# A graph layer on 8192 nodes: the projected features become the stationary operand, and masks of 512 rows move past them

## The chip, the cores and the metric

The kernel runs on one core of a Trainium2 chip. The metric is the time of one execution on the device in microseconds (us), as the median of several runs.

## What is computed

`x` is [8192, 256] in float32 and `adj` is [8192, 8192] in int32, with mostly zeros. The reference, cut to what matters, is:

```
h    = max(layernorm(x), 0)
mask = (adj > 0)
deg  = sum(mask, axis=1)
agg  = mask @ h / max(deg, 1)
out  = relu(concat(h @ W_self + b_self, agg @ W_nb + b_nb) @ W_comb + b_comb)
y    = x + out
```

The weights of the layer can be multiplied together ahead of time, so that `z = h @ (W_nb W_comb[256:])` is found first, and the large product is `mask @ z`. The part `h @ (W_self W_comb[:256])`, called `own`, needs no mask.

## The kernel before

**Blocks.** `adj` is cut into four blocks by halves of its rows and columns (A11, A12, A21, A22), and the large product is made with seven products of blocks in place of eight (M1 to M7). Each of the seven takes a sum or a difference of blocks of the mask (an operand, O1 to O7) and a sum or a difference of blocks of z. A mask is held as one byte per entry, which TensorE reads as an fp8 number; VectorE makes a sum of two masks with bitwise operations on words of four bytes. z is held as two fp16 numbers, a high one and a low one, so a tile of z is 128 partitions by 256 columns (128 high, 128 low).

**Ahead of the products (lines 598 to 602 and the loops of the other engines up to line 518).** 32 pairs of row tiles of x are loaded, normalised, transposed by TensorE (`turn`, L559) and projected (`project`, L577: 12 matmuls of 512 columns per pair). ScalarE empties PSUM into `kept` (`evict`, L464), SyncE stores `own` in the output tensor in HBM (`store_own`, L320), GpSimd makes the combinations of z (`combine`, L404 and L406), and ScalarE and VectorE write them to `t16` as high and low parts (L470, L701).

**The products (lines 604 to 642).** There are 32 row pairs with two halves of the contraction each, so 64 steps. A step multiplies seven operands, in the order M4, M3, M5, M2, M6, M7, M1 (`ORDER`). For each of the seven, `product` issues 16 matmuls: the stationary operand is a 128x128 tile of mask bytes, and a tile of z of 256 columns moves past it. In M2, M5, M4 and M3 a 257th column of constants gives the degrees. The results of a pair lie in PSUM with rows of the graph on partitions; a group of matmuls goes on for two steps.

**Feeding a step.** Each step needs four blocks of 1 MB of int32, one per entry of `stage` (`load_block`, L306 to L312, on SyncE's queue, in the order A12, A21, A22, A11). `stage` holds one step only: the next load of a block starts when the block has been turned into bytes. VectorE does that for A22 and A11 (`form`, L714, straight into the operands O4 and O3), ScalarE for A12 and A21 (`form`, L478, into `plain`, which holds two steps). Then VectorE makes the other five operands (`difference`: L729, L732 and L735) in one of two sets of operands.

**After each pair.** When the products of a pair are done, ScalarE copies parts of PSUM (L529, L533), and VectorE merges, takes the reciprocal of two degrees per partition (L751), multiplies by it as a scalar per partition, adds `own` and x, and SyncE stores 256 KB. These pieces of VectorE's work stand between its calls of `form`, from line 913 on. The order of the work on each engine is the order of the program; nothing is reordered.

## Time and profile before

| | us |
|---|---|
| median of 3 runs | 909.89 (909.89 to 910.0) |
| the profiled execution | 910.26 |
| its span, first to last instruction | 908.4 |
| TensorE busy in matmuls | 894.4 (98%) |
| VectorE busy | 638.1 (70%) |
| ScalarE busy | 379.6 (42%) |
| moved by DMA | 312.76 MB, 344 GB/s over the span |

The span is read in three stretches: the projections up to about 117 us, the products from there to about 904 us, and the end. A busy time is a sum over instructions, and on an engine that overlaps one instruction with the next, the distance from one start to the next start tells more than the duration of one.

### The profile page before, as it was taken

To read this page: it belongs to the slowest core of one execution; us is meant where nothing else is said; L and a number is where in the kernel's file an instruction comes from. 1 tells how busy PE (TensorE), PEld (TensorE's weight loads), DVE (VectorE), ACT (ScalarE), POOL (GpSimd) and SP (SyncE) were. 2 spreads that over 40 slices of the span, in tenths; PEclk is the share of its full clock that TensorE was granted. 3 is DMA by queue.
4 is the path that set the end of the run, shared out by engine and by line. 5 is a ranking of instruction groups with operands and counts; after the bars stand their busy time and mean duration, and the time that the engine had idled before them with its cause. 6 is when DMAs were issued, how large, how long until landed. Compare 5 with 4: busy or idle time off the path is not lost. (4 is left out here: it accounts for less than half of the span.)

```text
span 908.4 us, 18518 instructions
## 1 busy us (share of the span) xinstructions
PE 894.4 (98%) x7726; PEld 755.3 (83%) x7726; DVE 638.1 (70%) x1238; ACT 379.6 (42%) x325; POOL 93.6 (10%) x122
## 2 busy tenths in 40 slices
PE   7999899999999999999999999999999999999997
PEld 5555488888888888888888888888888888888886
DVE  5999866777676666667776676666666677667763
ACT  3999853333333333333333333333333333333320
POOL 3888830000000000000000000000000000000000
PEclk9999999999999999999999999999999999999999
DMA  6586779999999999999999999999999999999940
GB/s 214 174 287 235 267 249 417 398 409 405 377 378 374 377 385 380 382 379 371 366 376 373 365 376 367 379 374 389 374 391 359 380 376 368 375 371 371 372 198 13
DMA packets 61506, 312.76 MB, mean 344 GB/s; under 512 B 6896, under 2 KB 8304, under 8 KB 28656
## 3 DMA queue, kind: packets, MB, share of 16 engines
q1 hardware_dynamic: 60880, 311.06, 87.9%
q8 instruction: 61, 1.00, 0.4%
q10 hardware_dynamic: 544, 0.52, 0.2%
q14 instruction: 21, 0.17, 0.1%
HBM read 294.78 MB, written 16.78 MB: 343 GB/s over the span
## 5 line engine op out<-in xcount | busy, mean ns | idle before, releaser
L635 PE MATMUL banks<-t,operands 128*128 128x257 f16 x7168 | 786.2, 272 | 0.1
L635 PEld LDWEIGHTS banks<-t,operands 128*128 128x128 fp8e4 x7168 | 695.3, 97 | 91.1 <-issue 0.3
L478 ACT ACTIVATE plain<-stage,few 128x2048 uint8<-128x2048 int32 x128 | 256.1, 2002 | 312.7 <-DMA stage<-in_adj_dram 311.4
L714 DVE TENSOR_SCALAR operands<-stage 128x2048 uint8<-128x2048 int32 x128 | 156.6, 1230 | 33.7 <-DMA stage<-in_adj_dram 33.6
L729 DVE TENSOR_TENSOR operands<-plain,operands 128x1024 uint32<-128x1024 uint32 x64 | 78.5, 1226 | 73.2 <-PE banks L635 67.3
L745 DVE TENSOR_TENSOR work<-banks,work 128x512 f32<-128x512 f32 x32 | 22.1, 692 | 134.2 <-ACT work L529 134.2
L577 PE MATMUL banks<-t,xh 128*128 128x512 f16 x384 | 87.6, 379 | 1.0 <-DVE xh L695 1.0
L732 DVE TENSOR_TENSOR operands<-plain,operands 128x1024 uint32<-128x1024 uint32 x64 | 78.2, 1222 | 0.0
L577 PEld LDWEIGHTS banks<-t,xh 128*128 128x128 f16 x384 | 37.5, 98 | 40.1 <-DVE xh L695 1.2
L529 ACT ACTIVATE work<-banks 128x516 f32<-128x516 f32 x32 | 19.2, 600 | 99.8 <-PE banks L635 99.8
L533 ACT ACTIVATE work<-banks 128x256 f32<-128x256 f32 x31 | 11.9, 383 | 82.1 <-PE banks L635 82.1
L735 DVE SCALAR_TENSOR_TENSOR operands<-operands 128x512 uint32<-128x512 uint32 x64 | 44.1, 688 | 0.0
L695 DVE SCALAR_TENSOR_TENSOR xh<-banks,xh 128x512 f16<-128x512 f32 x32 | 21.9, 684 | 5.8 <-ACT xh L455 5.7
L701 DVE TENSOR_TENSOR t<-operands,t 128x896 f16<-128x896 f32 x22 | 24.5, 1115 | 1.7 <-ACT t L470 1.6
L651 DVE BATCH_NORM_STATS2 few<-t 128x6 f32<-128x256 f32 x60 | 21.9, 411 | 4.6 <-DMA t<-in_x_dram 4.6
L464 ACT ACTIVATE operands<-banks 128x1024 f32<-128x1024 f32 x22 | 22.6, 1025 | 5.7 <-PE banks L577 2.8
L559 PEld LDWEIGHTS banks<-ident,t 128*128 128x128 f32 x120 | 14.3, 141 | 12.7 <-ACT t L448 4.7
L406 POOL TENSOR_TENSOR operands<-operands 128x256 f32<-128x256 f32 x22 | 24.6, 1119 | 1.7
L559 PE MATMUL banks<-ident,t 128*128 128x128 f32 x120 | 18.3, 275 | 5.3 <-DVE xh L695 1.8
L470 ACT ACTIVATE t<-operands 128x896 f16<-128x896 f32 x22 | 20.8, 948 | 3.1 <-POOL operands L406 3.1
L448 ACT ACTIVATE t<-t,few 128x256 f32<-128x256 f32 x30 | 17.8, 601 | 10.1 <-DVE few L683 10.1
L772 DVE SCALAR_TENSOR_TENSOR own<-own,c_row 128x512 f32<-128x512 f32 x32 | 21.9, 684 | 0.0
(78 smaller groups left out, 360.1 us busy)
## 6 DMA issues: line engine op xcount, KB each, us to landing
stage<-in_adj_dram SPq DMA_DIRECT2D x256, 1024.0 KB, 9.2
xh<-in_x_dram SPq DMA_DIRECT2D x32, 256.0 KB, 8.6
own<-out_dram SPq DMA_DIRECT2D x32, 256.0 KB, 10.0
out_dram<-xh SPq DMA_DIRECT2D x31, 256.0 KB, 5.7
t<-in_x_dram SPq DMA_DIRECT2D x30, 256.0 KB, 4.6
out_dram<-operands SPq DMA_DIRECT2D x22, 256.0 KB, 2.5
out_dram<-work SPq DMA_DIRECT2D x10, 256.0 KB, 2.2
plain<-in_x_dram SPq DMA_DIRECT2D x2, 256.0 KB, 5.4
```

Source lines behind the costliest of these rows:

```text
L406: pool.tensor_tensor(z[:, 5:7, :], z[:, 0:4:3, :], z[:, 4:5, :].to_broadcast([P, 2, P]), ALU.add).then_inc(combined, 1)
L464: act.activation(kept[j % RING][:, 0:4 * D].rearrange("p (a t w) -> p t a w", a=2, t=2), pair_ps[j % RING][:, :, :].rearrange("p t (a w) - ...
L478: act.activation(plain[:, i % 2, b - A12, :].bitcast(U8), stage[:, b, :], ACT.Sigmoid, bias=steep, scale=STEEP, saturate=False).then_inc(f ...
L559: mm = pe.transpose(turn_ps[j % 2][:, at:at + P], x_tile(j, t)[:, half * P:(half + 1) * P], ident[:, :])
L577: mm = pe.matmul(pair_ps[j % RING][:, t, :].rearrange("p (a n) -> p a n", a=2), h_t[:, j % RING, i, t, half, :], w12[:, w, half, :].rearra ...
L635: mm = pe.matmul(banks[:, n, 0:width], bytes_of[:, k, :], t16[:, KQ * h + k, SLOT[n], 0:width], start=(h == 0 and k == 0), stop=(h == 1 an ...
L701: dve.tensor_tensor(t16[:, j, :, P:D], kept_z(j), t16[:, j, :, 0:P], ALU.subtract).then_inc(t_low, 1)
L714: dve.tensor_scalar(operand(i, o).bitcast(U8), stage[:, b, :], 0.0, float(MINUS_ONE_BYTE), ALU.is_gt, ALU.mult).then_inc(formed_v, 1)
L729: dve.tensor_tensor(slots[i % 2][:, 0:2, :], plain[:, i % 2, :, :], twice(a11), ALU.bitwise_xor).then_inc(operand_ready, 1)
L732: dve.tensor_tensor(slots[i % 2][:, 2:4, :], plain[:, i % 2, :, :], twice(a22), ALU.bitwise_xor).then_inc(operand_ready, 1)
L735: dve.scalar_tensor_tensor(operand(i, O1), a22, SIGN_OFF, a11, ALU.bitwise_and, ALU.bitwise_xor).then_inc(operand_ready, 1)
L745: dve.tensor_tensor(prod_a[:, :, 0:P], banks[:, M2:M2 + 4, 0:P], prod_a[:, :, 0:P], ALU.add).then_inc(merged_a, 1)
```

## The change

The seven products stay, and so does the order M4, M3, M5, M2, M6, M7, M1. What is turned round is which operand is stationary.

- **Products.** The rows of the mask are now taken 512 at a time: 8 rounds of 8 steps (`ROUNDS`, `PARTS`), each step with 4 tiles of 128 in the contraction. For each of these tiles the high and the low 128 columns of z are stationary in turn, and 512 bytes of masks per partition move past them. The results have features on partitions and 512 rows of the graph in a bank, and a group of matmuls goes on for 8 steps. There is no 257th column any more.
- **Degrees.** VectorE counts the mask bytes: in each step five more instructions of `prepare` (`absolute`, `joined`, `quartered`, `halved`, and the sum into `total`). Once in a round ScalarE turns `total` into fp16 (`cast_total`), TensorE adds it up over partitions with a matrix of ones, twice (`spread_total`, into bank 7), VectorE takes both results (`hold_degree`) and the reciprocal of 128x1024 numbers (`invert`).
- **Feeding a step.** `plain` now holds one step in place of two, so ScalarE's `form` of step i waits until `prepare(i - 1)` has used it (`joined`). SyncE's queue carries the loads of adj alone; `own`, x and the results go on ScalarE's queue, 1 MB each per round in place of 256 KB per pair. The first step's A12 and A21 are formed by VectorE.
- **End of a round.** ScalarE copies the banks of M4 and M3, and VectorE takes the others as they are done (`take_outer`, `take_inner`), in step 7 of the round; `hold_degree` and `invert` follow in the next step, `add_to_own` in the one after it, and `add_x` two steps later.
- **Projections.** `own` is now made with features on partitions: 24 matmuls of 256 columns per pair in place of 12 of 512. The pieces that made the row of biases and the columns of constants are gone.
- **The last two steps** are interleaved so that M4, M3, M5 and M2 are done first; the end works on pieces of 512 and then 256 columns.

The core of the diff:

```diff
-        plain = sb("plain", [P, 2, 2, WORDS], U32)
+        plain = sb("plain", [P, 2, WORDS], U32)
+        counts = sb("counts", [P, 2, WORDS], U32)
...
             def load_block(i, b):
...
                     if b in (A22, A11):
                         sp.wait_ge(formed_v, 2 * (i - 1) + 1 + (b == A11))
+                    elif i == 1:
+                        sp.wait_ge(formed_p, 1 + (b == A21))
                     else:
-                        sp.wait_ge(formed_s, 2 * (i - 1) + 1 + (b == A21))
+                        sp.wait_ge(formed_s, 2 * (i - 2) + 1 + (b == A21))
...
             def form(i, b):
                 act.wait_ge(stage_full[b], (i + 1) * DONE)
-                if i >= 2:
-                    act.wait_ge(operand_ready, 3 * (i - 2) + 2)
+                act.wait_ge(operand_ready, 3 * (i - 1) + 2)
+                act.wait_ge(joined, i)
...
+            for s in range(STEPS):
+                r, part = divmod(s, PARTS)
+                if part == PARTS - 1 and r < ROUNDS - 1:
+                    copy(r, M4)
+                    copy(r, M3)
+                if s + 2 < STEPS:
+                    form_both(s + 2)
+                if r == 0 and part == 2:
+                    load_own(0)
+                if part == PARTS - 2:
+                    cast_total(r)
+                if part == 2 and r > 0:
+                    load_again(r - 1)
+                    rectify(r - 1, 0)
+                    rectify(r - 1, 1)
+                if part == 4 and r > 0:
+                    store(r - 1)
+                    load_own(r)
...
-                for k in range(KQ):
-                    mm = pe.matmul(banks[:, n, 0:width], bytes_of[:, k, :], t16[:, KQ * h + k, SLOT[n], 0:width],
-                                   start=(h == 0 and k == 0), stop=(h == 1 and k == KQ - 1))
+                for k in range(K_TILES):
+                    for low in range(2):
+                        mm = pe.matmul(banks[:, n, :], t16[:, K_TILES * part + k, SLOT[n], low * P:(low + 1) * P],
+                                       bytes_of[:, k, :], start=(part == 0 and k == 0 and low == 0),
+                                       stop=(part == PARTS - 1 and k == K_TILES - 1 and low == 1))
...
+            def spread_total(r, t):
+                if t == 1:
+                    pe.wait_ge(deg_held, 2 * r + 1)
+                elif r > 0:
+                    pe.wait_ge(deg_held, 2 * r)
+                pe.wait_ge(ones_set, 1)
+                pe.wait_ge(total_cast, r + 1)
+                pe.matmul(banks[:, SPREAD, :], ones[:, :], total_16[:, t, :], start=True, stop=True).then_inc(spread, 1)
...
+            for s in range(STEPS - 2):
+                r, part = divmod(s, PARTS)
+                for at, n in enumerate(ORDER):
+                    product(r, part, n)
+                    if part == PARTS - 1 and at == 1:
+                        spread_total(r, 0)
+                    if part == 0 and r > 0 and at == 3:
+                        spread_total(r - 1, 1)
...
+            def prepare(i):
+                dve.wait_ge(formed_v, 2 * (i + 1))
...
+                dve.tensor_scalar(counts[:, :, :], operands[:, i % 2, PLACE_OF[O3]:PLACE_OF[O3] + 2, :], SIGN_OFF, None,
+                                  ALU.bitwise_and).then_inc(absolute, 1)
+                if i >= 2:
+                    dve.wait_ge(product_done, 7 * (i - 1))
...
+                    dve.wait_ge(formed_s, 2 * i)
+                dve.tensor_tensor(operands[:, i % 2, 0:2, :], plain[:, :, :], twice(a11), ALU.bitwise_xor
+                                  ).then_inc(operand_ready, 1)
+                dve.tensor_tensor(operands[:, i % 2, 2:4, :], plain[:, :, :], twice(a22), ALU.bitwise_xor
+                                  ).then_inc(operand_ready, 1)
+                dve.wait_ge(absolute, i + 1)
+                dve.tensor_tensor(counts_2, counts_2, plain_2, ALU.add).then_inc(joined, 1)
+                dve.scalar_tensor_tensor(operand(i, O1), a22, SIGN_OFF, a11, ALU.bitwise_and, ALU.bitwise_xor
+                                         ).then_inc(operand_ready, 1)
+                dve.wait_ge(joined, i + 1)
+                dve.tensor_tensor(counts_2[:, :, 0:2, :], counts_2[:, :, 0:2, :], counts_2[:, :, 2:4, :], ALU.add
+                                  ).then_inc(quartered, 1)
...
+            def invert(r):
+                dve.wait_ge(deg_held, 2 * (r + 1))
+                dve.reciprocal(rdeg, rdeg).then_inc(rdeg_ready, 1)
...
+            for s in range(STEPS - 2):
+                r, part = divmod(s, PARTS)
+                base = {n: 7 * s + at + 1 for at, n in enumerate(ORDER)}
+                prepare(s + 1)
+                form(s + 2, A22)
+                form(s + 2, A11)
+                if part == PARTS - 1:
+                    hold_degree(r, 0)
+                    take_outer(r, base)
+                    take_inner(r, base)
+                if part == 0 and r > 0:
+                    hold_degree(r - 1, 1)
+                    invert(r - 1)
+                if part == 1 and r > 0:
+                    add_to_own(r - 1)
+                if part == 3 and r > 0:
+                    add_x(r - 1)
+            prepare(STEPS - 1)
```

`counts_2` and `plain_2` are views of the words as 16-bit numbers, 2048 per partition. `take_outer` is four and `take_inner` is four instructions on 128x512 from PSUM; `hold_degree` is one of that shape; `add_to_own` is four instructions on 128x1024 in float32, and `add_x` is one on 128x2048.

## Rows read from the trace of the kernel before

**Rows 1.** The page: busy time by engine, and slices of the span.
```profile
PE 894.4 (98%) x7726; PEld 755.3 (83%) x7726; DVE 638.1 (70%) x1238; ACT 379.6 (42%) x325; POOL 93.6 (10%) x122
PEclk9999999999999999999999999999999999999999
```

**Rows 2.** Stretches: length, busy by engine (instructions), TensorE's clock, DMA share, GB/s.
```profile
140.00:160.00 20.00, 20.00 (x185) 17.67 (x184) 12.58 (x21) 6.57 (x5) 0.00 (x0) 1.00 1.02 416
160.00:200.00 40.00, 39.91 (x365) 35.10 (x363) 30.69 (x63) 17.65 (x12) 0.00 (x0) 1.00 1.01 404
...
400.00:600.00 200.00, 200.00 (x1826) 176.94 (x1824) 138.37 (x260) 73.86 (x50) 0.00 (x0) 1.00 0.96 375
```

**Rows 3.** TensorE's timeline, end of the projections, start and end of the products.
```profile
106.52 2.75 PE L577 MATMUL banks<-t,xh 128*128 128x512 f16 x12
...
109.54 7.93 PE L577 MATMUL banks<-t,xh 128*128 128x512 f16 x36
...
117.31 4.89 PE L635 MATMUL banks<-t,operands 128*128 128x257 f16 x43
...
902.28 1.36 PE L635 MATMUL banks<-t,operands 128*128 128x256 f16 x11
```

**Rows 4.** Groups of TensorE: busy us, mean ns of one, idle before.
```profile
L635 PE MATMUL banks<-t,operands 128*128 128x257 f16 x7168 | 786.2, 272 | 0.1
L635 PEld LDWEIGHTS banks<-t,operands 128*128 128x128 fp8e4 x7168 | 695.3, 97 | 91.1 <-issue 0.3
...
L577 PEld LDWEIGHTS banks<-t,xh 128*128 128x128 f16 x384 | 37.5, 98 | 40.1 <-DVE xh L695 1.2
```

**Rows 5.** VectorE's timeline: start, duration, line; a pair's end and a step.
```profile
506.12 0.69 DVE L745 TENSOR_TENSOR work<-banks,work 128x512 f32<-128x512 f32 x1 [4.11 <-ACT work L529]
506.73 0.15 DVE L746 TENSOR_TENSOR few<-work 128x2 f32<-128x2 f32 x1
...
514.38 1.22 DVE L729 TENSOR_TENSOR operands<-plain,operands 128x1024 uint32<-128x1024 uint32 x1
...
515.52 1.22 DVE L732 TENSOR_TENSOR operands<-plain,operands 128x1024 uint32<-128x1024 uint32 x1
516.65 0.68 DVE L735 SCALAR_TENSOR_TENSOR operands<-operands 128x512 uint32<-128x512 uint32 x1
517.26 1.22 DVE L714 TENSOR_SCALAR operands<-stage 128x2048 uint8<-128x2048 int32 x1
```

**Rows 6.** Groups of VectorE and ScalarE: busy us, mean ns of one, idle before.
```profile
L478 ACT ACTIVATE plain<-stage,few 128x2048 uint8<-128x2048 int32 x128 | 256.1, 2002 | 312.7 <-DMA stage<-in_adj_dram 311.4 <-DVE operands L735 1.0
L464 ACT ACTIVATE operands<-banks 128x1024 f32<-128x1024 f32 x22 | 22.6, 1025 | 5.7 <-PE banks L577 2.8 <-DVE t L701 2.8
L529 ACT ACTIVATE work<-banks 128x516 f32<-128x516 f32 x32 | 19.2, 600 | 99.8 <-PE banks L635 99.8
L763 DVE TENSOR_TENSOR work<-banks,work 128x256 f32<-128x256 f32 x31 | 12.9, 416 | 0.0
L749 DVE TENSOR_SCALAR few<-few 128x2 f32<-128x2 f32 x32 | 5.4, 169 | 1.1
L751 DVE RECIPROCAL few<-few 128x2 f32<-128x2 f32 x32 | 5.3, 167 | 1.1
L746 DVE TENSOR_TENSOR few<-work 128x2 f32<-128x2 f32 x32 | 4.8, 152 | 0.0
```

**Rows 7.** The tile stage: its loads' time to landing, over the span.
```profile
DMA to landing us min/median/max: 4.8/9.2/10.6
```

**Rows 8.** Waits on SyncE's queue: us in total, times, longest.
```profile
SPq L312 <- DVE operands L714: 397.3, 120, 7.6
SPq L312 <- ACT plain L478: 169.8, 70, 4.6
```

**Rows 9.** The last instructions of VectorE and of SyncE's queue.
```profile
905.96 0.29 DVE L856 SCALAR_TENSOR_TENSOR xh<-own,xh 128x128 f32<-128x128 f32 x1
906.28 0.33 SPq L335 DMA_DIRECT2D out_dram<-xh  x1
```

More of the change, by code:

```diff
@@ new lines, in _, with rectify_end @@
+            r = ROUNDS - 1
+            act.wait_ge(formed_v, 2 * STEPS - 1)
+            act.dma_start(x_end, x_turned[r, :, :, :]).then_inc(x_again, DONE)
+            copy(r, M4)
+            copy(r, M3)
+            def rectify_end(b, at, count):
+                act.wait_ge(own_added, count)
+                act.activation(own[:, b, at], own[:, b, at], ACT.Relu, bias=c_col[:, b // 2:b // 2 + 1],
+                               scale=1.0 / Z_HELD).then_inc(relued, 1)
+            everything, low, high = slice(0, ROWS), slice(0, ROWS // 2), slice(ROWS // 2, ROWS)
@@ L547, in _ @@
+            rectify_end(1, everything, 2 * r + 1)
+            rectify_end(2, everything, 2 * r + 2)
+            act.wait_ge(x_added, r + 1)
+            act.dma_start(out[r, :, 1:3, :], x_end[:, 1:3, :]).then_inc(stored, DONE)
+            rectify_end(3, everything, 2 * r + 4)
+            rectify_end(0, low, 2 * r + 5)
+            rectify_end(0, high, 2 * r + 6)
         @block.tensor
@@ L859, in _, with add_x @@
+            def add_x(r):
+                dve.wait_ge(relued, 2 * (r + 1))
+                dve.wait_ge(x_again, (r + 1) * DONE)
+                dve.tensor_tensor(work, work, own, ALU.add).then_inc(x_added, 1)
             for p in range(2):
@@ new lines, in _ @@
+            prepare(STEPS - 1)
+            r = ROUNDS - 1
+            hold_degree(r, 0)
+            take_outer(r, {M5: LAST_BASE + 7, M2: LAST_BASE + 8})
+            hold_degree(r, 1)
+            invert(r)
+            dve.wait_ge(rdeg_ready, r + 1)
+            dve.wait_ge(m2_taken, 2 * r + 2)
+            dve.tensor_tensor(work[:, 0, :], work[:, 0, :], rdeg[:, 1, :], ALU.mult).then_inc(scaled, 1)
+            dve.wait_ge(m5_taken, 2 * r + 2)
+            dve.tensor_tensor(work[:, 3, :], work[:, 3, :], rdeg[:, 0, :], ALU.mult).then_inc(scaled, 1)
@@ new lines, in _ @@
+            dve.wait_ge(relued, 2 * r + 3)
+            dve.tensor_tensor(x_end[:, 3, :], x_end[:, 3, :], own[:, 3, :], ALU.add).then_inc(x_added, 1)
+            dve.wait_ge(product_done, LAST_BASE + 14)
+            dve.wait_ge(own_added, 2 * r + 3)
+            halves = slice(0, ROWS // 2), slice(ROWS // 2, ROWS)
+            for n, at in enumerate(halves):
+                dve.tensor_tensor(work[:, 2, at], banks[:, M7, at], rdeg[:, 0, at], ALU.mult).then_inc(m7_scaled, 1)
+            for n, at in enumerate(halves):
+                dve.wait_ge(m7_scaled, n + 1)
+                dve.tensor_tensor(own[:, 0, at], own[:, 0, at], work[:, 2, at], ALU.subtract).then_inc(own_added, 1)
@@ L940 @@
+            for n, at in enumerate(halves):
+                dve.wait_ge(relued, 2 * r + 4 + n)
+                dve.tensor_tensor(x_end[:, 0, at], x_end[:, 0, at], own[:, 0, at], ALU.add).then_inc(x_added, 1)
+_INS = ["x", "x_turned", "adj", "L0_gnn_W_self", "L0_gnn_W_nb", "L0_gnn_W_comb", "biases"]
 def kernel(**inputs):
```

575 lines of the change are left out of this document (254 added, 321 removed).

## Prediction

> **What bounds the kernel now.** I read the page first: TensorE is busy for 98% of the span, and its granted clock stands at full speed, the higher of its two levels (2.4 GHz), in every slice [rows 1]. A busy share alone does not say that an engine sets the time, so the groups come next: the 7168 matmuls of the products waited 0.1 us in all [rows 4]. The timeline then gives their pace. They run from 117.31 to 902.28 + 1.36 = 903.64, so 786.3 us, or 109.7 ns from start to start [rows 3]. So TensorE's stream sets the time before. What else is close to full is seen in the stretches: the DMA engines are at 0.96 in the middle of the span, at 375 GB/s [rows 2]; ScalarE's `form` waited 311.4 us for the blocks of adj [rows 6]; and SyncE's queue waited 397.3 and 169.8 us for a `form` to empty a block before it could load the next [rows 8]. These waits cost nothing as long as TensorE has its next operands, but they show that the feed has little room.
>
> **TensorE's stream.** The columns stay the same in number but for the 257th; the matmuls become half as many. The pace of 512 columns is in the trace: 36 of the projections lie between 109.54 and 117.31, so 215.8 ns each [rows 3]. 3584 of them take 773.4 us against 786.3: **-12.9**. Reading the bytes as moving operand and fp16 as stationary one is in no row in this combination; the loads of the two kinds of weights take 97 and 98 ns [rows 4], and both lie under a matmul, so I take no cost for it. The 16 `spread_total` are 16 x 0.216: **+3.5**. The projections become 24 matmuls of at most 109.7 ns in place of 12 of 215.8, 43 ns more for each of 32 pairs: **+1.4**. Ahead of the last pair VectorE now has five `form`s, before it had four and one xor, which takes as long; ScalarE has two fewer there (2.0 us each [rows 6]). So I leave the rest of the projections unchanged, with 1 us on either side.
>
> **The end.** When the last `spread_total` is issued, TensorE has 48 matmuls left, 10.4 us. VectorE has two takes and `hold_degree` (1.9), `invert` (1.2, below), twelve instructions on 512 columns (0.61 from start to start, as L735 to L714), one on 1024 (1.14, as L729 to L732) and six halves of 256 (0.42 each at most) [rows 5, 6], with some 1.2 us of waits for ScalarE between them: 15.2 us, so it ends 4.8 after TensorE. The store of 256 KB takes some 2.5 us more; before, the end took 908.4 - 903.64 = 4.8 in all (the last store, of 64 KB, was issued at 906.28 and took 2.1 [rows 9]). **+2.5.** The sum so far is -5.5: the profiled execution's 910.3 becomes 904.8. It stands 0.4 over the median, so **904.4** if TensorE still sets the time.
>
> **The feed.** One round is 56 x 8 x 0.2158 + 2 x 0.2158 = 97.1 us on TensorE. Against that:
> DMA moves 32 blocks of adj and three more of 1 MB (own, x, the result). A block of 1.0486 MB takes 2.52 us at 416 GB/s, and 2.68 at 375 / 0.96 = 391 [rows 2]; I take 2.60. 35 blocks are 91.0 (88.2 to 93.8).
> VectorE has per step two `form`s at 1.14, two xors at 1.14 and O1 at 0.61, 5.2 as before [rows 5]. New are `absolute`, `joined`, `quartered`, `halved` and the sum. No row has a two-input operation on halfwords. If they go by the word, as L714 makes 2048 results in the 1.14 in which L729 makes 1024, they take 0.6, 1.14, 0.6, 0.35 and 0.35; if by the element, as L729, 1.14, 2.2, 1.14, 0.61 and 0.61. The inputs of `joined` have as many bytes as those of L729, and L714 shows that one result per cycle is no limit of the engine, so I take the first: with 0.3 for two waits on itself, 8.5 a step (11.1 at the other end).
> ScalarE has 8 x 4.0 of `form`s a round, and besides two copies at 0.6, the cast and two rectifications on 1024 columns at about 1.0 and the issue of three DMAs [rows 6]: some 38 us, so it is far from full; SyncE's queue has the loads of adj alone and no longer waits for results.
> At the end of a round come `take_outer`, `take_inner` and `hold_degree`, nine at 0.61 (L745 to L746 [rows 5]), 5.5; then `hold_degree` and `invert`, then `add_to_own`, 4 x 1.14 = 4.6; later `add_x`, 2.2. `invert` is 1024 reciprocals. L751 takes 167 ns for two, and L749, an operation on one input, 169 [rows 6]: by that it goes as any other, 1.2 us. L746 takes 152; the 15 ns between them, if they are the price of two elements, make 7.7 us for 1024 and `invert` 8.9. I take 1.2, as L749 is the nearest in form. The Trainium skill (VectorE: DVE Perf Modes, First, the fixed hardware budget) has reciprocals made by an iterated divide with a repeat count of 8; by that `invert` would be an estimated 8.7 us, and the sum that of the second rival below. The trace's two-element rows don't decide it.
>
> Each of the two is below 97.1. But they can't overlap freely. A block is loaded only when its `form` has emptied its place; a load takes 4.8 us even at the least [rows 7]; `plain` has lost its second half, so A12 and A21 are formed only after `joined` of the step before; and SyncE issues A12, A21, A22, A11 in that order, so a place of VectorE's that is long empty waits behind ScalarE's. Without extras one turn of this circle, which serves every second step, is ScalarE's first `form` 2.0 [rows 6], four blocks 10.4, the latency 4.8 - 2.6 = 2.2, VectorE's second `form` 1.2, and 4.1 from `absolute` to the end of `joined`: 19.9 us, against 24.2 of two steps on TensorE. So plain steps keep up. At the end of a round, 5.5 + 1.8 + 4.6 = 11.9 us of VectorE's work stand between one step's `form`s and the next `prepare`, the four places stay full or wait for ScalarE, and DMA stands still. VectorE gains 10.4 - 8.5 = 1.9 a step on DMA, so two of these three steps give back 3.8: DMA idles between 8.1 and 11.9 us a round, and I take 10.0. A round of the feed is then 91.0 + 10.0 = 101.0, 3.9 more than TensorE's. The first round lives on what the projections left ready, and the last has no round behind it, so six rounds pay: **+23.4**. TensorE will wait for it at `spread_total`, which needs the count of the round's last step, and everything behind it in TensorE's queue waits too. That gives 904.4 + 23.4 = **927.8**, say 928. With the bounds of block and idle time the round is 96.3 to 105.7, the time 904 to 956. What I can't price is the clock: no row shows it after TensorE has waited several us.
>
> **Rivals.**
> *The feed keeps up (not slower; chance 0.26).* For it speaks that 96.3 is within the bounds, and that before the feed ran at 0.96 without a wait of TensorE's. It decides at 6.1 us of DMA idle per round at 2.60 a block, or 2.49 a block at 10.0 idle: below these TensorE sets the time, 904.4, within 899 to 908.
> *`invert` at 8.9 us (0.23).* VectorE's step after a round grows by 7.7, of which 1.9 is the lead that DMA would have had: 5.8 more of idle time in each of six rounds, 34.8, and 7.7 at the end: 928 + 42.5 = 970. Against it, L749.
> *Halfwords at one per cycle (0.11).* VectorE needs 11.1 a step and 8 x 11.1 + 14.1 = 102.9 a round, 5.8 more than TensorE; with no lead left to give back, up to 4 us of the loads' time come on top: 35 to 59 more, 939 to 963, say 950. On this the Trainium skill (VectorE: DVE Perf Modes, The perf-mode tier table) gives a two-input operation on 16-bit numbers twice the rate of one on float32, which is the price that I took; no row here shows it.
>
> **How the numbers follow.** The forecast has 0.40: 928, by itself within 912 to 945. The range leaves out about one in ten on either side: 902, inside the case where the feed keeps up, to 973, just above that of the slow `invert`. No change means within 0.2%, about what a measurement of this kernel can tell from none (1.8 us). Only the feed that keeps up is faster, less what of it ends above 908: 0.25. The strip of 1.8 us on either side of 909.9 lies at the low end of the forecast: 0.03. The rest is slower: 0.72.
>
> **What would show it.** In the profile after: products at 215.8 ns from start to start and full clock; waits of TensorE, one a round from the second on, before the first `spread_total`, released by ScalarE's cast, some 4 us each; DMA at rest for about 10 us a round just when VectorE takes the banks and scales; VectorE's `joined` near 1.2 us, `invert` near 1.2 us, and about 8.5 us of its time a step. The prediction is wrong if TensorE's idle time in the products stays under 5 us in all, if TensorE waits in plain steps too (then the circle of loads is longer than 19.9), or if `invert` is several us long.

## The result, and the profile after

The changed kernel takes **955.7 us** (median of 4 runs, 952.9 to 958.5) against 909.9 for the kernel before: 1.0504 times as long, 95% interval 1.0468 to 1.0539. The forecast was 928, within 902 to 973. The profiled execution took 957.25, with a span of 955.1. Lines of code below are those of the changed kernel, where `form` is L772 on VectorE and L440 on ScalarE, a product L665, `spread_total` L678, `cast_total` L501, `hold_degree` L829 and `invert` L833.

First the page, busy time by engine and TensorE's granted clock in 40 slices:

```profile
PE 898.8 (94%) x4550; PEld 451.2 (47%) x4550; DVE 796.3 (83%) x983; ACT 373.3 (39%) x303; POOL 91.5 (10%) x99
...
PEclk9999999999999999999998999999999999999988
```

Against [rows 1], VectorE is busy for 158 us more, and TensorE's share has fallen from 98% to 94%. Half as many matmuls of twice the length would have left it full; so something now makes it wait. The groups (busy us, mean ns of one, idle before) say where, and what the new instructions cost:

```profile
L665 PE MATMUL banks<-operands,t 128*128 128x512 fp8e4 x3584 | 787.2, 382 | 5.7 <-DVE arena L840 3.4 <-DVE operands L772 2.2
...
L678 PE MATMUL banks<-arena,ones 128*128 128x512 f16 x16 | 7.5, 468 | 32.1 <-ACT arena L501 32.1
...
L772 DVE TENSOR_SCALAR operands<-stage 128x2048 uint8<-128x2048 int32 x128 | 155.3, 1232 | 127.8 <-DMA stage<-in_adj_dram 127.7
...
L807 DVE TENSOR_TENSOR counts<-counts,plain 128x2048 uint16<-128x2048 uint16 x64 | 77.9, 1217 | 0.0
L833 DVE RECIPROCAL arena<-arena 128x1024 f32<-128x1024 f32 x8 | 52.4, 6553 | 0.3
...
L440 ACT ACTIVATE plain<-stage,few 128x2048 uint8<-128x2048 int32 x126 | 247.1, 1996 | 515.6 <-DVE counts L807 438.5 <-DMA stage<-in_adj_dram 77.1
```

Three readings. TensorE waited 0.1 us for the products before [rows 4]; now it waits 32.1 us ahead of `spread_total` and 5.7 ahead of products. `joined` (L807) takes 1.217 us for 2048 halfwords, as long as an operation on 1024 words. And one `invert` takes **6.55 us**, where the forecast had 1.2. ScalarE's `form`, which before waited for DMA almost alone [rows 6], now waits 438.5 us for `joined`.

The waits (us in total, times, longest) put the same on the queues:

```profile
PE banks L678 <- ACT arena L501: 32.1, 7, 5.7
...
SPq L312 <- ACT plain L440: 600.1, 124, 12.6
SPq L312 <- DVE operands L772: 82.3, 52, 3.6
```

The order of the two SyncE rows has turned round since [rows 8]: the loads of adj now stand for 600.1 us behind ScalarE's forms, which stand behind VectorE. The timeline shows one round of it (start, duration, line, and in brackets the idle time before with its releaser):

```profile
228.51 0.68 DVE L829 TENSOR_SCALAR arena<-banks 128x512 f32<-128x512 f32 x1
...
541.82 0.68 DVE L829 TENSOR_SCALAR arena<-banks 128x512 f32<-128x512 f32 x1
542.54 6.55 DVE L833 RECIPROCAL arena<-arena 128x1024 f32<-128x1024 f32 x1
549.01 0.63 DVE L794 TENSOR_SCALAR counts<-operands 128x1024 uint32<-128x1024 uint32 x1
...
551.82 1.22 DVE L807 TENSOR_TENSOR counts<-counts,plain 128x2048 uint16<-128x2048 uint16 x1
...
553.15 3.90 ACT L440 ACTIVATE plain<-stage,few 128x2048 uint8<-128x2048 int32 x2 [11.63 <-DVE counts L807]
...
617.91 1.04 ACT L501 ACTIVATE arena<-total 128x1024 f16<-128x1024 uint8 x1
...
619.10 0.58 PE L678 MATMUL banks<-arena,ones 128*128 128x512 f16 x1 [4.24 <-ACT arena L501]
...
849.76 0.68 DVE L829 TENSOR_SCALAR arena<-banks 128x512 f32<-128x512 f32 x1
...
931.55 10.52 PE L665 MATMUL banks<-operands,t 128*128 128x512 fp8e4 x48
...
933.45 6.55 DVE L833 RECIPROCAL arena<-arena 128x1024 f32<-128x1024 f32 x1
...
951.30 0.82 DVE L995 TENSOR_TENSOR stage<-stage,arena 128x256 f32<-128x256 f32 x2 [0.24 <-ACT arena L557]
```

While VectorE inverts, from 542.54 to 549.09, ScalarE has nothing to do: its next `form` needs the `joined` behind the inversion, and starts at 553.15 after 11.63 us of rest. Not all of this rest is the inversion's. The run invert_as_product below has a multiplication in its place, and there the same `form` of the same round waits 5.8 us less:

```profile
535.13 2.00 ACT L440 ACTIVATE plain<-stage,few 128x2048 uint8<-128x2048 int32 x1 [5.83 <-DVE counts L807]
```

My reading of what follows is that the loads behind it are late, so the last step's count is late, and at 619.10 TensorE has waited 4.24 us for it; the runs below test it. From the second `hold_degree` of the first round (228.51) to that of the seventh (849.76) are six rounds of **103.5 us**, where TensorE needs 97.1. I use this measure, the round, for every run below. It is taken on VectorE, so a first round can come out shorter than TensorE's when VectorE starts late and catches up. The last lines show the end: the 48 last products are over at about 931.55 + 48 x 0.216 = 941.9, `invert` at 940.0, and the span ends at 955.1, 13.2 after TensorE; before it was 4.8.

Last, a stretch right after that wait, by windows (length, busy by engine, granted clock, DMA share, GB/s):

```profile
600.00:614.80 14.80, 14.80 (x69) 6.57 (x67) 8.08 (x10) 4.70 (x3) 0.00 (x0) 1.00 1.01 424
614.80:619.10 4.30, 0.06 (x2) 0.04 (x2) 3.00 (x5) 4.30 (x4) 0.00 (x0) 0.97 0.92 320
619.10:622.00 2.90, 2.90 (x7) 0.98 (x8) 2.87 (x4) 0.82 (x2) 0.00 (x0) 0.50 0.99 387
...
624.00:626.00 2.00, 2.00 (x11) 0.88 (x9) 1.53 (x3) 1.98 (x2) 0.00 (x0) 1.00 0.99 414
```

After the idle 4.3 us TensorE works at a granted clock of 0.50, its lower level of 1.2 GHz, and is back at 2.4 GHz by 624. In all, the products took 787.2 us. In the run double_as_product below TensorE waits for nothing in the products and its clock is full in every slice of the page, and there the same group takes 776.3:

```profile
L670 PE MATMUL banks<-operands,t 128*128 128x512 fp8e4 x3584 | 776.3, 379 | 0.0
```

So the lower clock took some 10.9 us. From the first product (113.98) to the last (941.9) are 828 us: eight rounds of 97.1 make 776.9, and the other 51 are these 10.9 and some 40 of waits. The groups have 37.8 of them as idle time, as they count the last matmul ahead of a wait at 0.38 us and not at its pace of 0.216.

### The profile page after: what moved, and what is told of

Its sections match the earlier page's. It is cut to its first block, busy times and chain, and to the rows that moved or that the text cites. A ratio compares the mean times of both kernels' runs of the same rounds, so it can differ in the third digit from the quotient of the medians.

```text
span 955.1 us, 11646 instructions
## 1 busy us (share of the span) xinstructions
PE 898.8 (94%) x4550; PEld 451.2 (47%) x4550; DVE 796.3 (83%) x983; ACT 373.3 (39%) x303; POOL 91.5 (10%) x99
## 4 chain that ended last, share of the span: by engine, by line
DMA 38%; DVE 33%; issue 12%; PE 11%; ACT 3%; POOL 2%; SPq 1%; DVEq 0%; POOLq 0%; ACTq 0%
DMA stage<-in_adj_dram 37%; PE banks L665 11%; DVE operands L772 8%; DVE operands L804 3%; DVE operands L802 3%; DVE counts L807 3%; DVE few L709 2%; DVE counts L794 1%; DVE counts L811 1%; DVE operands L808 1%; DVE t L759 1%; DVE counts L819 1%; DVE arena L829 1%; DVE arena L874 1%; SPq L312 1%
## 5 line engine op out<-in xcount | busy, mean ns | idle before, releaser
L665 PE MATMUL banks<-operands,t 128*128 128x512 fp8e4 x3584 | 787.2, 382 | 5.7 <-DVE arena L840 3.4
L665 PEld LDWEIGHTS banks<-operands,t 128*128 128x128 f16 x3584 | 352.9, 99 | 437.3 <-issue 19.8
L440 ACT ACTIVATE plain<-stage,few 128x2048 uint8<-128x2048 int32 x126 | 247.1, 1996 | 515.6 <-DVE counts L807 438.5
L772 DVE TENSOR_SCALAR operands<-stage 128x2048 uint8<-128x2048 int32 x128 | 155.3, 1232 | 127.8 <-DMA stage<-in_adj_dram 127.7
L807 DVE TENSOR_TENSOR counts<-counts,plain 128x2048 uint16<-128x2048 uint16 x64 | 77.9, 1217 | 0.0
L833 DVE RECIPROCAL arena<-arena 128x1024 f32<-128x1024 f32 x8 | 52.4, 6553 | 0.3
L600 PE MATMUL banks<-t,arena 128*128 128x256 f16 x384 | 47.2, 273 | 1.0 <-DVE arena L753 1.0
L604 PE MATMUL banks<-arena,t 128*128 128x256 f16 x384 | 47.2, 273 | 0.0
L794 DVE TENSOR_SCALAR counts<-operands 128x1024 uint32<-128x1024 uint32 x64 | 44.3, 692 | 1.2
L811 DVE TENSOR_TENSOR counts<-counts 128x1024 uint16<-128x1024 uint16 x64 | 43.7, 683 | 0.0
L600 PEld LDWEIGHTS banks<-t,arena 128*128 128x128 f16 x384 | 37.5, 98 | 5.2 <-DVE arena L753 1.2
L604 PEld LDWEIGHTS banks<-arena,t 128*128 128x128 f16 x384 | 37.6, 98 | 4.4
L429 ACT ACTIVATE arena<-banks 128x1024 f32<-128x1024 f32 x32 | 32.8, 1024 | 13.5 <-DVE t L759 11.2
L678 PE MATMUL banks<-arena,ones 128*128 128x512 f16 x16 | 7.5, 468 | 32.1 <-ACT arena L501 32.1
L759 DVE TENSOR_TENSOR t<-arena,t 128x896 f16<-128x896 f32 x32 | 35.6, 1114 | 1.1 <-ACT t L434 1.0
L819 DVE TENSOR_TENSOR counts<-counts 128x512 uint16<-128x512 uint16 x56 | 23.8, 425 | 1.9
```

The costliest lines, as they stand in the source:

```text
L440: act.activation(plain[:, b - A12, :].bitcast(U8), stage[:, b, :], ACT.Sigmoid, bias=steep, scale=STEEP, saturate=False).then_inc(formed_s, 1)
L600: pe.matmul(into[:, 1, t * D:(t + 1) * D], h_t[:, j % RING, i, t, half, :], w12[:, w, half, (1 + t) * D:(2 + t) * D], start=(at == 0), sto ...
L604: mm = pe.matmul(into[:, 0, f * D:(f + 1) * D].rearrange("p (t m) -> p t m", t=2), w12[:, w, half, W_OWN + f * P:W_OWN + (f + 1) * P], h_t ...
L665: mm = pe.matmul(banks[:, n, :], t16[:, K_TILES * part + k, SLOT[n], low * P:(low + 1) * P], bytes_of[:, k, :], start=(part == 0 and k == ...
L772: dve.tensor_scalar(operand(i, o).bitcast(U8), stage[:, b, :], 0.0, float(MINUS_ONE_BYTE), ALU.is_gt, ALU.mult).then_inc(formed_v, 1)
L794: dve.tensor_scalar(counts[:, :, :], operands[:, i % 2, PLACE_OF[O3]:PLACE_OF[O3] + 2, :], SIGN_OFF, None, ALU.bitwise_and).then_inc(absol ...
```

## The experiments

Each is the changed kernel with one thing altered, unless it says otherwise. The table has the round as defined above, worked out from the starts of `hold_degree` in each trace, and the time.

| run | round, us | median, us | times the kernel before (95%) |
|---|---|---|---|
| the changed kernel | 103.5 | 955.7 | 1.0504 (1.0468 to 1.0539) |
| invert_as_product | 100.4 | 926.3 | 1.0183 (1.0155 to 1.0212) |
| invert_twice | 110.0 | 1008.9 | 1.1079 (1.1059 to 1.1099) |
| invert_split | 101.5 | 933.6 | 1.0256 (1.0240 to 1.0272) |
| root_alone | 100.6 | 930.4 | 1.0215 (1.0200 to 1.0231) |
| plain_double | 97.4 | 908.5 | 0.9995 (0.9978 to 1.0011) |
| double_as_product | 96.5 | 900.6 | 0.9898 (0.9882 to 0.9915) |
| double_twice | 104.6 | 965.1 | 1.0608 (1.0586 to 1.0630) |
| spread_late | 104.3 | 954.0 | 1.0487 (1.0448 to 1.0527) |
| filled_wait | 103.9 | 955.4 | 1.0496 (1.0469 to 1.0523) |
| load_order | 102.8 | 954.7 | 1.0502 (1.0474 to 1.0529) |
| small_transfers | 99.8 | 931.8 | 1.0233 (1.0218 to 1.0248) |
| double_end | 97.5 | 905.7 | 0.9962 (0.9945 to 0.9979) |
| double_root | 96.5 | 902.1 | 0.9906 (0.9889 to 0.9922) |

### What `invert` costs

**invert_as_product**

```
-                dve.reciprocal(rdeg, rdeg).then_inc(rdeg_ready, 1)
+                dve.tensor_scalar(rdeg, rdeg, 1.0, None, ALU.mult).then_inc(rdeg_ready, 1)
```

> Leaves out the inversion: `invert` multiplies by one in place of the reciprocal, so the results are scaled by the degree and not by its inverse. Theory `feed and invert` (VectorE's 6.55 us reciprocal delays the forms and so the loads of the next step, and the feed is what TensorE waits for): `invert` near 1.2 us, the end 5.4 us shorter, the 32.1 us of waits ahead of `spread_total` down to under 8 us, and the 13.7 us that products lose at the lower clock down to under 4; time 906 to 918. Rival `feed without invert` (the round of DMA is longer than TensorE's by itself, as the prediction had it, 101.0 against 97.1): waits of about 4 us a round stay, only the end's 5.4 us and some 10 us of the rest go; 928 to 942. Rival `place` (the wait is there because `spread_total` stands early in TensorE's order): 948 to 951, the end's 5.4 us alone.

Measured: 926.3 us, 29.4 less. Its group of `invert`'s line:

```profile
L833 DVE TENSOR_SCALAR arena<-arena 128x1024 f32<-128x1024 f32 x8 | 5.6, 694 | 0.3
```

TensorE's two largest waits in the products (L840 is VectorE's, where `take_outer` empties the bank of M5 that a product of the next round writes):

```profile
PE banks L665 <- DVE arena L840: 9.9, 7, 3.0
PE banks L678 <- ACT arena L501: 9.3, 7, 4.0
```

Its last products on TensorE's timeline:

```profile
907.36 10.52 PE L665 MATMUL banks<-operands,t 128*128 128x512 fp8e4 x48
```

The multiplication takes 0.69 us, so 5.86 are gone per round. In spans, 955.1 against 925.1, the 30.0 lie so: 1.0 ahead of the first `hold_degree` of the measure, 18.8 in six rounds (3.1 each), 4.4 in the last round, 5.8 at the end. TensorE still waits 19.2 us, and the round is still 3.3 over TensorE's. So neither my theory (906 to 918) nor the rival (928 to 942) was met in its number, but the rival's statement holds: the feed is longer than TensorE's round by itself, and `invert` is a second cost on top.

**invert_twice**

```
                 dve.reciprocal(rdeg, rdeg).then_inc(rdeg_ready, 1)
+                dve.wait_ge(rdeg_ready, 2 * r + 1)
+                dve.reciprocal(rdeg, rdeg).then_inc(rdeg_ready, 1)
```

> A second reciprocal behind the first in every round, so `invert` takes 2 x 6.55 us; two inversions give the degree back, so the results are scaled by the degree. Theory `feed and invert`: leaving the inversion out took 29.4 us for 5.45 us of VectorE per round, 5.4 of them at the end and 24 in the rounds; a lead, if there is one, is used up, so each further us comes through whole in six or seven rounds and once at the end: 6.55 x (7 to 8) = 46 to 52 more, 1000 to 1010. Rival `in proportion` (the same 5.4 us of time per us): 35 more, 988 to 994. Rival `beside` (the rounds' `invert` lies beside DMA, the end's alone counts): 960 to 964.

Measured: 53.2 us more, 8.1 x 6.55; the round grew by 6.5. The first 5.86 us of inversion had cost 3.1 a round, the next 6.55 cost all of 6.5: VectorE has some slack, a lead of up to 2.7 us a round, and `invert` as changed has used it up.

**invert_split** moves nothing off VectorE; it spreads the inversion. `add_to_own`, `add_x` and the transfers that go with them come one step later, which the diff here leaves out.

```
                 prepare(s + 1)
+                if part == 1 and r > 0:
+                    invert(r - 1, (2,))
                 form(s + 2, A22)
+                if part == 1 and r > 0:
+                    invert(r - 1, (3,))
                 form(s + 2, A11)
...
-                    invert(r - 1)
+                    invert(r - 1, (0, 1))
```

> The reciprocal of the rounds in four quarters of 256 (1.64 us each): two where it stood, two between the `form`s of the next step; `add_to_own` and all that follows it one step later. The work is the same. Theory `burst` (a plain step has room to spare on VectorE, and what hurts is that takes, hold, `invert` and scaling stand together behind one step's forms): the waits of TensorE fall from 37 us to 15 to 25; 930 to 945. Rival `sum` (the feed has no room in plain steps either, so only the sum of VectorE's work in a round counts): 950 to 958.

Measured: 933.6, inside what `burst` expected. The inversion takes as long in all, by its group:

```profile
L835 DVE RECIPROCAL arena<-arena 128x256 f32<-128x256 f32 x32 | 54.4, 1727 | 0.0
```

54.4 us in quarters against 52.4 in one piece, and yet 22.1 us are gone. So it is not the sum of VectorE's work alone that hurts, but also that much of it stands in one place, between one step's forms and the next `prepare`. Of the 7.3 us that the run with the multiplication is faster still, some 5.8 lie at the end, where this kernel inverts all at once. How much of the gain comes from the quarters and how much from the scaling and the transfers one step later was not separated.

### Where the wait stands, and the clock

**spread_late**

```
-                    if part == PARTS - 1 and at == 1:
+                    if part == PARTS - 1 and at == 6:
                         spread_total(r, 0)
...
-                    hold_degree(r, 0)
                     take_outer(r, base)
                     take_inner(r, base)
+                    hold_degree(r, 0)
```

> The first `spread_total` of a round moves from behind the second product of the round's last step to behind its last one, 5 x 8 x 0.216 = 8.6 us later, and its `hold_degree` behind `take_inner`; nothing else. Theory `feed and invert`: the step that TensorE waits for is late with its operands too, so the wait moves to the products of the next steps and most of the 37 us of idle time stays; 945 to 958. Rival `place`: the longest wait of 5.7 us is shorter than the 8.6 that the instruction moves, so all waits and the time at the lower clock go: 955.7 - 37 - 13 = 903 to 912.

Measured: 954.0, no gain. The wait went to the products that write a bank which `take_outer` has to empty first, by the list of waits:

```profile
PE banks L665 <- DVE arena L840: 29.3, 6, 5.7
```

The `place` rival falls: where TensorE's order asks for the count decides the name of the wait here, and hardly its size (35.6 us idle in the products, against 37.8).

**filled_wait**

```
+                        if r > 0:
+                            pe.wait_ge(deg_held, 2 * r)
+                            for _ in range(18):
+                                pe.matmul(banks[:, SPREAD, :], ones[:, :], t16[:, 0, 0:2, :], start=True, stop=True)
                         spread_total(r, 0)
```

> Ahead of the first `spread_total` of each round but the first, 18 matmuls of 512 columns (18 x 0.216 = 3.9 us) with results that are thrown away, into the bank that `spread_total` then writes: TensorE works where it would wait. Theory `clock follows the wait` (the 13.7 us that the products lose at the lower clock come from TensorE's waits of 4 to 6 us): granted clock near 1.00 after the first round, the waits down to about 1 us each, the products at 215.8 ns, and 8 to 13 us less; 942 to 949. Rival `clock apart from the wait`: the clock stays at 0.98 and the time within 3 us of that of the changed kernel, 953 to 959.

Its groups of TensorE, the added matmuls in L688:

```profile
L665 PE MATMUL banks<-operands,t 128*128 128x512 fp8e4 x3584 | 779.5, 380 | 14.0 <-DVE arena L844 12.4 <-DVE operands L776 1.6
...
L688 PE MATMUL banks<-t,ones 128*128 128x512 f16 x108 | 24.3, 379 | 0.0
...
L678 PE MATMUL banks<-arena,ones 128*128 128x512 f16 x16 | 6.3, 391 | 9.8 <-ACT arena L501 9.8
```

With TensorE busy where it had waited, the mean granted clock rose from 0.979 to 0.992 and the products took 7.7 us less (779.5 against 787.2); so the clock did follow the wait. But the time did not move (955.4, in the range of the rival, whose reason is not borne out): idle and filled time together went from 37.8 to 23.8 + 24.3 = 48.1 us. The expected gain of 8 to 13 us failed because TensorE does not set the time. What it won back of the lower clock, it then waited.

### The single `plain`

**plain_double**

```
-                act.wait_ge(operand_ready, 3 * (i - 1) + 2)
-                act.wait_ge(joined, i)
-                act.activation(plain[:, b - A12, :].bitcast(U8), stage[:, b, :], ACT.Sigmoid, ...
+                if i >= 2:
+                    act.wait_ge(operand_ready, 3 * (i - 2) + 2)
+                    act.wait_ge(joined, i - 1)
...
+                act.activation(plains[i % 2][:, b - A12, :].bitcast(U8), stage[:, b, :], ACT.Sigmoid, ...
```

> `plain` gets its second half back (4 KB a partition): ScalarE forms A12 and A21 of a step without waiting for the xors and `joined` of the step before. Theory `feed and invert`: the circle ScalarE's form, load, VectorE's form, `joined` opens, ScalarE's blocks come free up to a step earlier, DMA no longer rests during `invert`; ScalarE's 438 us of waiting for `joined` go and those of TensorE fall from 32 us to under 12; 912 to 932. Rival `VectorE alone` (A22 and A11 wait for VectorE's forms behind `invert` whatever ScalarE does): waits stay above 25 us, 948 to 956.

Measured: 908.5, no different from the kernel before (0.9978 to 1.0011), and 47 us less than the changed kernel with all of `invert` in place. It lies below the 912 to 932 expected. TensorE's waits in the rounds are gone but for one in the last, ScalarE's 438.5 us of waiting for `joined` are 66.4, and SyncE's queue waits mostly for VectorE again, as in [rows 8]:

```profile
PE banks L683 <- ACT arena L506: 1.9, 1, 1.9
...
SPq L313 <- DVE operands L777: 380.0, 120, 12.4
SPq L313 <- ACT arena L445: 265.4, 97, 6.5
...
ACT arena L445 <- DVE counts L812: 66.4, 8, 9.6
...
DVE operands L777 <- DMA stage<-in_adj_dram: 80.7, 53, 5.8
```

**double_as_product** and **double_twice** take `plain` double and alter `invert` as the two runs above did.

> `plain` in two halves and the inversion left out (multiplication by one; the results are scaled by the degree). Theory `one ring` (with `plain` double TensorE sets the time and VectorE's `invert` lies beside it in the rounds; only the end's 5.4 us is on the path): 908.5 - 5.4 = 903, within 901 to 905. Rival `two costs` (single `plain` and `invert` are two costs that add up, 29.4 us for the second whatever the first does): under 885, which TensorE's stream of 777 us between 114 us ahead and some 8 behind does not allow, or at the least 897, if anything besides the end is gained.

> `plain` in two halves and the reciprocal taken twice (2 x 6.55 us a round; the results are scaled by the degree). Theory `one ring`: in the rounds the second one still lies beside TensorE, as VectorE was busy for 94 of 105 us and ScalarE's blocks no longer wait for it: 908.5 + 6.6 = 915 by the end alone, up to 925 if the room of 11 us a round is partly out of reach. Rival `single plain only shifts the point` (the room is used up): 6.55 in each of seven rounds and at the end, 950 to 961.

Without the inversion: 900.6 us, 7.9 less, of which 5.9 lie at the end and 1.9 are the wait of the last round. Five of the six rounds take TensorE's 97.1, and the first one 93.6, as VectorE comes late into it; by the starts of TensorE's products that round, too, is 97.1. With two: 965.1, 56.7 more, above even the rival's 961. My `one ring` theory fell here. I had taken VectorE's 11 us of rest in a round for room; in plain_double it spends 80.7 us in all waiting for loads of adj, so much of that rest may be late loads, not room. What holds is simpler. Single `plain` and inversion each lengthen the round of the feed, and nearly add up: 110.0, 103.5 and 100.4 with two, one and no inversion and single `plain`; 104.6, 97.4 and at most 97.1 with `plain` double. `plain` is worth 5.4 to 6.1 us a round where the feed sets the time, and below 97.1 TensorE hides the rest.

### The feed's other parts

**load_order**

```
-                for b in (A12, A21, A22, A11):
+                for b in (A12, A22, A11, A21):
```

> The changed kernel with SyncE's loads of a step in the order A12, A22, A11, A21 in place of A12, A21, A22, A11, so that VectorE's two places no longer wait in the queue behind ScalarE's second. Theory `head of the line` (the prediction's step: a place of VectorE's that is long empty waits behind ScalarE's): the rest of DMA shrinks by up to ScalarE's 2.0 us a round, 6 rounds and more: 935 to 948. Rival `circle` (the two places come free at nearly the same time, 3.5 and 4.0 us behind `joined`, and what counts is the length of ScalarE's circle): 952 to 960, or slower by up to 10, as A21 comes later.

Measured: 954.7, no difference. The order does act on VectorE, whose wait for its own loads was 127.7 us in the changed kernel and is 57.9 here; but it now waits for ScalarE's second block, whose load comes last:

```profile
DVE operands L802 <- ACT plain L440: 60.6, 32, 4.2
DVE operands L772 <- DMA stage<-in_adj_dram: 57.9, 32, 5.0
```

One wait is traded for the other. So this order wins nothing back. What it costs by itself that a place of VectorE's waits in the queue behind ScalarE's, as a step of the prediction had it, stays open.

**small_transfers** (it leaves most of the output out)

```
-                act.dma_start(own, out[r, :, :, :]).then_inc(own_loaded, DONE)
+                act.dma_start(own[:, 0:1, :], out[r, :, 0:1, :]).then_inc(own_loaded, DONE)
```

and the same for `work` and x, and for `work` and the result.

> The three transfers of 1 MB a round (own, x, the result) move a quarter of their bytes, so most of the output is left out: 2.25 MB or 2.25 x 2.60 = 5.9 us of DMA less per round. Theory `DMA's share` (a round of the feed is DMA's work plus its rest, as the prediction added them): 5.9 us less in each of six or seven rounds, 35 to 41: 912 to 922. Rival `circle` (the loads of adj wait for places, not for bandwidth, and the three transfers fill time in which DMA rests or delay only single loads): 940 to 956.

Measured: 931.8, between the two. The round fell by 3.7 us for 5.9 us of transfers: about six tenths of that DMA time is on the path. That the rest lies in times when DMA rested is my reading, which no run shows.

### A version that beats both

**double_end** (with `plain` double; the new order of VectorE's last instructions is left out of the diff)

```
+            dve.reciprocal(rdeg[:, 0, :], rdeg[:, 0, :]).then_inc(rdeg_ready, 1)
...
+            act.activation(rdeg[:, 1, :], rdeg[:, 1, :], ACT.Abs_reciprocal_sqrt).then_inc(root_ready, 1)
+            act.wait_ge(root_ready, 1)
+            act.activation(rdeg[:, 1, :], rdeg[:, 1, :], ACT.Square).then_inc(last_ready, 1)
```

> `plain` in two halves, as in the run before, and in the last round the reciprocal shared: the first 512 on VectorE ahead of the takes, the second 512 on ScalarE (an inverse root, then its square) beside VectorE's work, with VectorE's last instructions in an order that begins with what needs the first half. TensorE sets the time with `plain` double, so only the end can shrink: VectorE's chain there loses 3.3 us of the 6.55, and up to 3 more that lie in its waits: 902 to 906, against 908.5 and the 909.9 of the kernel before. Rival: ScalarE's two functions and their tables take longer than VectorE's other work, and the gain is given back: 907 to 911.

Measured: 905.7, 0.9962 (0.9945 to 0.9979). In it ScalarE's two instructions took 0.63 us each for 512 numbers; VectorE's reciprocal takes 3.35. So the last step was to move the whole inversion.

**double_root** and **root_alone** do this in every round, with `plain` double and single.

```
+            def invert(at, held, roots, ready):
+                act.wait_ge(deg_held, held)
+                act.activation(at, at, ACT.Abs_reciprocal_sqrt).then_inc(root_ready, 1)
+                act.wait_ge(root_ready, roots)
+                act.activation(at, at, ACT.Square).then_inc(ready, 1)
...
+                if part == 0 and r > 0:
+                    invert(rdeg, 2 * r, r, rdeg_ready)
```

> `plain` in two halves, and the whole inversion of every round moved from VectorE to ScalarE, as an inverse root and its square, in the last round in halves of 512 with VectorE's last instructions in the order of the run double_end. There each of the two took 0.63 us for 512 and a table load 1.28. Theory `sum per round` (the round is the longer of TensorE's 97.1 us and a feed whose own length grows and shrinks with VectorE's work): VectorE is 6.55 us a round better off, as with the inversion left out, and rounds are 97.1; the end is that of double_end, 22 us from the last `hold_degree` to the end of VectorE's chain, less 3.3: 896 to 902. Rival `table loads` (two of 1.28 us a round stand in ScalarE's circle, so its forms, and through them the loads, come 4 to 5 us late): rounds of 98 to 100, 903 to 915.

> The same inversion on ScalarE with the single `plain` of the changed kernel. Theory `sum per round`: single `plain` alone, with no inversion on VectorE, leaves a feed round of about 100 (100.4 with a multiplication in its place), so the gain is that of the run with the product, the end shortened by 1 to 3 us more: 920 to 928. Rival `table loads`: ScalarE's forms, on which the loads wait 600 us in all, stand behind 4 to 5 us more of its own work once a round, and rounds stay at 102 to 104: 935 to 955.

double_root: 902.1 us (just above the 896 to 902 expected), 0.9906 (0.9889 to 0.9922): **0.9% faster than the kernel before**. Its groups of the inversion on ScalarE:

```profile
L537 ACT ACT_TABLE_LOAD x8 | 10.3, 1283 | 0.1
...
L447 ACT ACT_TABLE_LOAD x7 | 9.0, 1283 | 0.1
L537 ACT ACTIVATE arena<-arena 128x1024 f32<-128x1024 f32 (+1 forms) x9 | 8.7, 962 | 42.3 <-DVE arena L847 42.3
L539 ACT ACTIVATE arena<-arena 128x1024 f32<-128x1024 f32 (+1 forms) x9 | 8.7, 962 | 0.3
```

The two `hold_degree` that bound its six rounds, 579.1 us apart, on VectorE's timeline:

```profile
224.41 0.68 DVE L847 TENSOR_SCALAR arena<-banks 128x512 f32<-128x512 f32 x1
...
803.48 0.68 DVE L847 TENSOR_SCALAR arena<-banks 128x512 f32<-128x512 f32 x1
```

The mean of 962 ns mixes seven instructions on 1024 numbers (1.06 us) and two on 512 (0.63). All four rows together are 36.7 us of ScalarE's time over the whole run, 15.7 less than VectorE's 52.4, on an engine with room. root_alone stayed at rounds of 100.6, as with the multiplication: the tables' rival falls, and what is left, 3.5 us over TensorE's round with no inversion on VectorE, goes with the second half of `plain`. Its time, 930.4, is above the 920 to 928 that I expected: the end, from the last `hold_degree` on, is 18.4 us, 1.8 longer than with the multiplication, not shorter.

## Why the prediction was right in sign and wrong in size

Its sum was 904.4 for TensorE's time and 23.4 for the feed. By the runs it is 900.6 (double_as_product, where TensorE sets the time) + 25.7 (926.3 - 900.6, the feed with single `plain`) + 29.4 (`invert`) = 955.7.

**The step that failed is the price of `invert`**: "I take 1.2, as L749 is the nearest in form". It measured 6.55, nearer to the other end, 8.9, that the prediction had worked out from L746. Two instructions of two elements each, at 167 and 169 ns, were read as a statement on elements, though little of their time was for elements: at the measured 6.4 ns, an estimated 13 of the 167. By the prediction's own arithmetic for the second rival, with 6.55 in place of 8.9, the growth of 5.35 less 1.9 of lead in six rounds and 5.35 at the end is 26.1, and the time 954. The mechanism was that of the rival, and only the size lay between: against the run with the multiplication the rounds grew by 3.1, where this working has 3.45. The Trainium skill (VectorE: DVE Perf Modes, First, the fixed hardware budget) has the reciprocal as an iterated divide with a repeat count of 8, an estimated 8.7 us here. The trace agrees that it takes several times what one pass takes (0.69 us for the multiplication on the same 1024 numbers), but shows 6.55 us, or 6.4 ns an element; the measurement decides.

**The feed without it came out in its number, and partly by luck**: a round of 101.0 was forecast, 100.4 and 100.6 measured. TensorE waits where it was forecast, ahead of `spread_total` for ScalarE's cast, 7 times and 4.6 us each; but these 4.6 are with an `invert` of 6.55, and with the multiplication 1.3 each are left there and 9.9 us in all have moved ahead of products. The rival that the feed keeps up fell. The account of it was less good than its sum. The six rounds of invert_as_product and the last five of double_as_product have, by windows (the last two numbers are the DMA share and GB/s):

```profile
227.50:829.98 602.48, 587.73 (x2702) 263.94 (x2701) 486.06 (x572) 212.42 (x126) 0.00 (x0) 0.99 0.92 366
318.04:803.66 485.62, 485.62 (x2252) 220.18 (x2251) 404.83 (x476) 180.61 (x105) 0.00 (x0) 1.00 0.95 379
```

With a DMA share of 0.92 a round of 100.4 has 92.4 us of work and 8.0 of rest, where 91.0 and 10.0 were taken: two misses that nearly cancel. And with `plain` double the rest is 4.9 us (0.95 of 97.1) with the same takes and scaling, under the 8.1 that the prediction had as the least; so these alone do not force it. DMA's work counts for six tenths, not whole (small_transfers), and another order of the queue gained nothing (load_order). What decides is `plain`: the prediction named its lost half as one link of the circle, found that plain steps keep up, and gave it no price. It is worth 47 us with the inversion in place, and 25.7 without.

**Rounds that pay**: six were taken; with the first and the last in part, the feed's excess is paid about seven times. invert_twice shows it: 53.2 / 6.55 = 8.1, once of it at the end.

**TensorE's time** was 3.8 too high. Products at 215.8 ns held (rounds of 97.1). The products began at 113.98, where 118.7 was forecast; what made the projections shorter was not tried.

**The end**: 7.3 us after TensorE was forecast; with the multiplication it is 925.1 - (907.36 + 10.4) = 7.3. The 13.2 of the changed kernel are that and `invert`.

**Halfwords** go two for one word: 2048 in 1.217 us, as 1024 words; so that rival fell. The Trainium skill (VectorE: DVE Perf Modes, The perf-mode tier table) has a two-input operation on 16-bit numbers at twice the rate of one on float32. The trace agrees, with words of four bytes in the place of float32: 1024 of them took 1.22 us [rows 5].

**The clock**, which the prediction could not price, falls as shown above; giving 7.7 of its 10.9 us back changed nothing in the time (filled_wait).

## What to carry to other kernels

An operation whose price grows with its elements can't be priced from an instruction of two; where the nearest rows differ by a factor, the two ends of the price are two forecasts, and a run with that instruction alone would settle it. Two delays on the same circle of buffers nearly added up here, and the engine that was full before hides only what stays below its own round: halving a buffer can turn every later delay into time. A wait's place in the queue only names it: moving it, or filling it with work, changed the profile here and not the time.

## What was not expected of the hardware

VectorE's reciprocal took 6.55 us for 1024 numbers a partition, 3.35 for 512 and 1.73 for 256, so some 6.3 ns for each further one. An inverse root and a square on ScalarE took 1.06 us each for 1024. Changing ScalarE's function there and back cost two loads of 1.283 us a round, and no time that the rounds show (100.6 in root_alone, 100.4 with the multiplication). In double_root the change back stands on ScalarE's timeline so:

```profile
415.69 1.06 ACT L537 ACTIVATE arena<-arena 128x1024 f32<-128x1024 f32 x1 [6.14 <-DVE arena L847]
416.78 1.06 ACT L539 ACTIVATE arena<-arena 128x1024 f32<-128x1024 f32 x1
417.86 1.28 ACT L447 ACT_TABLE_LOAD   x1
419.15 3.90 ACT L447 ACTIVATE arena<-stage,few 128x2048 uint8<-128x2048 int32 x2
```

The load begins 0.02 us after the square has ended, and `form` begins 0.01 us after the load. The Trainium skill (ScalarE: Activation LUTs, What ACT_TABLE_LOAD costs) has 1283 ns for the load and some 1380 more for a drain at every switch to a different set. The trace agrees with the first, and these starts leave no room for the second; the measurement decides.

And 4.3 us in which TensorE rested were followed by 2.9 us with its clock at 0.50.
